# Reordering the layernorm, transpose and projection work of a macaron layer's first stage

### What is the reference?

```
x = x + 0.5 * layernorm(x) @ sign(Wf).T
u = layernorm(x)
xc = silu(causal_conv4(u @ Wx.T));   z = u @ Wz.T          # 2048 features each
b, c = xc @ Wb.T, xc @ Wc.T;  dt = softplus(xc @ Wdt.T + b_dt)
y = ssd_scan(xc, b, c, dt, a) + d * xc                      # 8 heads, state 64
x = x + (groupnorm(y) * silu(z)) @ Wout.T
x = x + 0.5 * layernorm(x) @ sign(Wf).T
```

### What was edited?

The piece of work for one chunk is split into four: load and first layernorm (`p1a1_ln1`), transpose and FFN (`p1a1_t1f1`), second layernorm (`p1a1_ln2`) and its transpose (`p1a1_t2`). The loop over output tiles becomes a function of a range of tiles. The recording order of a pair is then new; every operation is still recorded once, with the buffers it had.

```diff
-        def p1a1_chunk(b, c):
+        def p1a1_ln1(b, c):
...
             dma("pool", v_x0.rearrange("p (a b) -> p a b", a=NT_A), x_view,
                 [], [kx0])
             layernorm(v_x0, kx0, v_utm, kut, par)
+
+        def p1a1_t1f1(b, c):
...
             dma("sp", x1_view, v_x1.rearrange("p (a b) -> p a b", a=NT_A),
                 [kx1], ["sp_x1"])
-            layernorm(v_x1, kx1, v_utm, kut, par)
-            transpose_u(v_utm, kut, v_ufm, kuf, CH_A)
+
+        def p1a1_ln2(b, c):
+            par = c % 2
+            layernorm(v_x1p[par], f"x1b_{par}", v_utmp[par], f"utm_{par}", par)
+
+        def p1a1_t2(b, c):
+            par = c % 2
+            transpose_u(v_utmp[par], f"utm_{par}", v_ufmp[c % 4],
+                        f"ufm_{c % 4}", CH_A)
...
-            p1a1_chunk(b, 0)
-            p1a1_chunk(b, 1)
-            for cp in range(NCH_B):
+
+            def wxwz(cp, ot_lo, ot_hi, b=b):
                 T0 = cp * CH_B
-                if cp + 1 < NCH_B:
-                    p1a1_chunk(b, 2 * cp + 2)
-                    p1a1_chunk(b, 2 * cp + 3)
...
-                for ot in range(KI):
+                for ot in range(ot_lo, ot_hi):
...
+            p1a1_ln1(b, 0)
+            p1a1_ln1(b, 1)
+            p1a1_t1f1(b, 0)
+            p1a1_t1f1(b, 1)
+            p1a1_ln2(b, 0)
+            p1a1_ln2(b, 1)
+            p1a1_t2(b, 0)
+            p1a1_t2(b, 1)
+            if NCH_B > 1:
+                p1a1_ln1(b, 2)
+                p1a1_ln1(b, 3)
+            for cp in range(NCH_B):
+                if cp + 1 < NCH_B:
+                    p1a1_t1f1(b, 2 * cp + 2)
+                    p1a1_t1f1(b, 2 * cp + 3)
+                    p1a1_ln2(b, 2 * cp + 2)
+                    p1a1_ln2(b, 2 * cp + 3)
+                    p1a1_t2(b, 2 * cp + 2)
+                    if cp + 2 < NCH_B:
+                        p1a1_ln1(b, 2 * cp + 4)
+                    if _PH >= 3:
+                        wxwz(cp, 0, 2)
+                    p1a1_t2(b, 2 * cp + 3)
+                    if cp + 2 < NCH_B:
+                        p1a1_ln1(b, 2 * cp + 5)
+                    if _PH >= 3:
+                        wxwz(cp, 2, KI)
+                elif _PH >= 3:
+                    wxwz(cp, 0, KI)
```

More of the change, by code:

```diff
@@ L431, in transpose_u @@
                              in_=bank[:, kt * 128:(kt + 1) * 128]))
-        def p1a1_chunk(b, c):
+        def p1a1_ln1(b, c):
             T0 = c * CH_A
             par = c % 2
[L436 to L439, removed]
+            v_x0, v_utm = v_x0p[par], v_utmp[par]
+            kx0, kut = f"x0_{par}", f"utm_{par}"
             x_view = bass.AP(dx.tensor, (b * L + T0) * D,
@@ L444, in p1a1_chunk @@
             layernorm(v_x0, kx0, v_utm, kut, par)
+        def p1a1_t1f1(b, c):
+            T0 = c * CH_A
+            par = c % 2
+            v_x0, v_x1 = v_x0p[par], v_x1p[par]
+            v_utm, v_u1f = v_utmp[par], v_u1fp[par]
+            kx0, kx1 = f"x0_{par}", f"x1b_{par}"
+            kut, ku1 = f"utm_{par}", f"u1f_{par}"
             transpose_u(v_utm, kut, v_u1f, ku1, CH_A)
@@ L482, in build_program @@
             p.op("dve", [], ["halo"], emit=lambda e: e.memset(halo[:], 0.0))
-            p1a1_chunk(b, 0)
-            p1a1_chunk(b, 1)
-            for cp in range(NCH_B):
+            def wxwz(cp, ot_lo, ot_hi, b=b):
                 T0 = cp * CH_B
-                if cp + 1 < NCH_B:
-                    p1a1_chunk(b, 2 * cp + 2)
-                    p1a1_chunk(b, 2 * cp + 3)
-                if _PH < 3:
-                    continue
-                for ot in range(KI):
+                pp = cp % 2
+                ku2a, ku2b = f"ufm_{2 * pp}", f"ufm_{2 * pp + 1}"
+                for ot in range(ot_lo, ot_hi):
                     bi = ot % 4
                     bank, bkey = psum[bi], PS[bi]
-                    pp = cp % 2
-                    ku2a, ku2b = f"ufm_{2 * pp}", f"ufm_{2 * pp + 1}"
                     def wxmm(e, ot=ot, bank=bank, pp=pp):
```

### Where does the old version spend its time?

The page is one execution under the profiler, slowest core; times in us unless marked ns, Lnnn a source line. Parts: engine busy times, 40 slices in busy tenths (PEclk is TensorE's granted clock), DMA queues, the critical chain, the costliest instruction groups (busy, mean ns, idle before and its releaser), DMA issues.

```text
span 7416.9 us, 68789 instructions; the slowest of 8 cores (7362.7 to 7416.9 us)
## 1 busy us (share of the span) xinstructions
PE 4090.2 (55%) x17618; PEld 1934.1 (26%) x17827; DVE 3208.9 (43%) x8603; ACT 1770.9 (24%) x3944; POOL 245.7 (3%) x349
## 2 busy tenths in 40 slices
PE   2344555555455555564556555566555546666776
PEld 1111222222122222222333333333333312222222
DVE  2244444445444444443443444433443345555554
ACT  0022222222222222220221222211222122333232
POOL 0000000000000000000000000000000010000000
PEclk9967777779677777786666666666665567766676
DMA  2201111111011111111211111211122132222221
GB/s 33 37 23 29 34 34 34 35 34 51 17 34 34 35 34 34 30 53 35 52 49 35 35 47 42 49 35 35 37 52 47 28 85 86 88 83 83 84 90 54
DMA packets 341890, 342.42 MB, mean 46 GB/s; under 512 B 145761, under 2 KB 276970, under 8 KB 341506
## 3 DMA queue, kind: packets, MB, share of 16 engines
q1 hardware_dynamic: 296034, 201.64, 9.6%
q0 software_dynamic: 45472, 136.37, 7.5%
HBM read 189.09 MB, written 150.99 MB: 46 GB/s over the span
## 4 chain that ended last, share of the span: by engine, by line
PE 37%; DVE 25%; issue 16%; ACT 13%; DMA 7%; DVEq 2%; ACTq 0%; SPq 0%; POOL 0%; POOLq 0%
PE pb L502 5%; PE pb L553 5%; PE pb L454 4%; PE pt L422 4%; PE pb L722 4%; PE pb L806 3%; PE pb L739 3%; DVE G L429 3%; DVE G L875 3%; ACT G L409 3%; PE pb L1108 2%; PE pt L336 2%; DVE G L1051 2%; ACT dumpA L362 2%; ACT dumpA L885 2%
## 5 line engine op out<-in xcount | busy, mean ns | idle before, releaser
L422 PE MATMUL pt<-identc,G 128*128 128x128 bf16 x1536 | 375.3, 255 | 988.3 <-ACT G L409 787.7
L553 PE MATMUL pb<-G,slotB 128*128 128x512 bf16 x2048 | 515.3, 397 | 428.8 <-ACT xpB L511 242.4
L429 DVE COPY G<-pt 128x128 bf16<-128x128 bf16 x1536 | 344.6, 224 | 587.2 <-PE pt L422 433.2
L1074 PE MATMUL pb<-slotB,G 128*128 128x512 bf16 x2015 | 527.7, 429 | 31.8 <-DVE acc_a L1031 29.1
L362 ACT ACTIVATE dumpA<-G 128x512 bf16<-128x512 bf16 x384 | 241.4, 629 | 1162.2 <-DVE G L464 622.2
L502 PE MATMUL pb<-G,slotA 128*128 128x512 bf16 x2048 | 514.5, 396 | 0.0
L1108 PE MATMUL pb<-wS,G 128*128 128x512 bf16 x992 | 303.9, 481 | 370.3 <-DVE G L429 369.9
L817 ACT ACTIVATE G<-pb,colT 128x128 bf16<-128x128 f32 x512 | 188.2, 367 | 1310.1 <-PE pb L806 1272.7
L422 PEld LDWEIGHTS pt<-identc,G 128*128 128x128 bf16 x1536 | 153.6, 103 | 1231.0 <-issue 1229.6
L553 PEld LDWEIGHTS pb<-G,slotB 128*128 128x128 bf16 x2048 | 188.3, 100 | 753.9 <-issue 585.4
L875 DVE TENSOR_SCALAR_CACHE_REDUCE G<-pb 128x256 bf16<-128x256 f32 x512 | 217.2, 424 | 328.8 <-ACT dumpA L885 197.5
(11 more groups left out here) (160 smaller groups left out, 6160.5 us busy)
## 6 DMA issues: line engine op xcount, KB each, us to landing
sp_xc<-G SPq DMA_DIRECT2D x64, 512.0 KB, 2.9
sp_z<-G POOLq DMA_DIRECT2D x64, 512.0 KB, 3.7
G<-sp_xc SPq DMA_DIRECT2D x64, 512.0 KB, 5.0
sp_y<-G POOLq DMA_DIRECT2D x64, 512.0 KB, 5.9
G<-sp_y SPq DMA_DIRECT2D x128, 256.0 KB, 4.1
G<-sp_z POOLq DMA_DIRECT2D x128, 256.0 KB, 3.8
out<-G SPq DMA_DIRECT2D x64, 512.0 KB, 3.1
G<-x POOLq DMA_DIRECT2D x32, 512.0 KB, 8.3
```

Source lines behind the costliest of these rows:

```text
L422: emit=lambda e, tt=tt, kt=kt, bank=bank: e.transpose(bank[:, kt * 128:(kt + 1) * 128], src[:, tt * D + kt * 128:tt * D + (kt + 1) * 128], ...
L429: e.tensor_copy(out=dst[:, kt * chunk + tt * 128:kt * chunk + (tt + 1) * 128], in_=bank[:, kt * 128:(kt + 1) * 128]))
L553: last = e.matmul(bank[:], slotB[:, k * INNER + ot * 128:k * INNER + (ot + 1) * 128], u2_rhs(k, pp), start=(k == 0), stop=(k == KD - 1))
L1074: last = e.matmul(bank[:], v_gy[:, k * CH_A + tt * 128:k * CH_A + (tt + 1) * 128], slotB[:, k * D + nh * 512:k * D + (nh + 1) * 512], star ...
```

### What were the times without the change?

| | us |
|---|---|
| time, median of 2 runs | 7394.59 (7394.28 to 7394.9) |
| time of the profiled execution | 7418.42 |
| span of its slowest core | 7416.9 |
| TensorE matmul busy | 4090.2 (55%) |
| VectorE busy | 3208.9 (43%) |
| ScalarE busy | 1770.9 (24%) |
| 1600 to 2200 us: TensorE, VectorE, ScalarE busy | 314.35, 268.32, 165.40 of 600 |
| granted TensorE clock there | 0.77 of full speed |

### What did the forecast say?

The prediction took a TensorE, VectorE, ScalarE chain through each chunk as the bound, with no engine full. Net 21 us in 12 periods (252) plus 37 in 2 (74) sum to 326 us saved, giving 7070 us, range 6970 to 7190.

### Faster or slower?

Run time went down by 4.8%.

The changed kernel takes 7044.71 us (median of 11 runs, 7009.9 to 7087.64), the kernel before beside it 7401.51 us (median of 10). The ratio is 0.9517, 95% interval 0.9488 to 0.9547: 357 us less by the medians, 4.8% faster.

The account below looks back on a forecast made before the run.

Parts of the forecast that it names:

- What bounds the stage: First stage: the chain TensorE, VectorE, ScalarE through each 256-token chunk, no engine full, TensorE busy about half.
- A pair's start: Last Wz matmul's end to first ScalarE copy of the next Wx result: 65 us in, 37 sooner than 102.
- the 27: In-order queues before the first Wx copy: two second layernorms, one chunk's copies and the next first layernorm, 27 us.
- one chunk's second layernorm would run under the other chunk's work: Within a pair of chunks: one second layernorm is hidden under the other chunk's work; no separate size given.
- The time given back after two tiles: Second insertion ahead of the third tile's copy: 15 us lost plus 1 for an added table load, so 16.
- The last start of each sequence: The 2 periods without a following layernorm: 37 us gained in each, 74 together.
- The opening of each sequence: The opening pairs of chunks: gain about nothing.
- The sum: Whole first stage: 252 us from 12 periods and 74 from 2, together 326 us gained.
- The strongest case against a gain: Output tiles: new gaps drop TensorE's clock, 2.3 us more in each of 256 tiles, about 7670 us; chance of slower 0.03.

Follow-up runs that it names:

- the split removed: Changed kernel with the second chunk's last transposes and second early layernorm recorded ahead of all 16 output tiles instead of after two; 6946.07 us, ratio 0.9373.

### Why was the prediction right, and where its terms were off?

**The main cause.** TensorE stood idle while one chunk's layernorm ran on VectorE and ScalarE, four times in each pair of chunks: 21.85 us for x and the first layernorm, 10.35 for the second chunk's, and 9.17 for each of the two second layernorms. The changed order lets much of this run under other work. Transposes waited 988.3 us in all before (core 6) and 420.7 after (core 3), with busy times almost the same. The new order within a pair alone (both FFNs, then both second layernorms) took 0.9563 of the time before, some 324 us off; the early start of the first layernorms alone took 0.9708 (216 us off), and loading x early alone 0.9867 (99 us off). So the layernorms' latency is the cause, the load's a part of it, and the pairing the larger half of the change.

**What bounds the stage** was said rightly: a chain through three engines, none of them full. 345 us were gained in this stage on core 3, and the rest of the kernel took 4075.9 us on that core before and after.

**A pair's start**, from the end of the last Wz matmul to ScalarE's first copy of a Wx result of the new pair, was forecast as 65 us instead of 102: 38 for both chunks' transposes and FFNs, then 27 for what stands ahead of the copy in the in-order queues. In the steady period read from the changed kernel it took 63.1: the FFNs ended 35.2 us in (1221.45 to 1256.68) and the queues took 27.9. The method, counting each queue item by item, carried the forecast, but the 27 was added up wrongly: three layernorms of 8.1 us and 5.0 of copies make 29.3, not 27. The measured 27.9 is less than these items in a row, since VectorE's sums of one second layernorm (from 1263.47) ran beside ScalarE's scaling of the other (from 1263.71). It was also said that one chunk's second layernorm would run under the other chunk's work. Only ScalarE's part of the sums did, under the other chunk's transposes (from 1240.28); VectorE began its part at 1257.39, after both FFNs, whose last steps stand ahead in its queue. What the pairing saves is that the second FFN no longer waits for the first chunk's second layernorm, and that the two such layernorms then overlap each other and the transposes.

**The time given back after two tiles**, forecast as 15 us plus 1 for a table load, held: the copy of the third tile came 19.64 us after that of the second, where it was 6.02 before, and the silu of that tile with its table load made the next gap 6.97 instead of 5.27, 15.3 us together. Part of it could be saved: the kernel in which the same work stands ahead of all tiles spent 10 to 11 us more in each steady start instead, and took 0.9373 of the time before, where the changed one took 0.9517.

**The last start of each sequence**, where no further layernorm follows, was put at 37 us, the figure of the other starts, although that figure counts a layernorm in. It measured 53 us from the last tile to the first copy (1387.19 to 1440.12) instead of 102, 49 gained, and the tiles behind it then gave back 7 to 10 us where nothing was forecast: the second chunk's transposes still stand between them.

**The opening of each sequence** came out near the forecast by luck. The opening pair was put at about nothing and the first start after it at 37 us. In the first sequence the opening pair gained 18.7 us (the next pair's first transposes began at 405.77 instead of 424.46), and the start after it only 19.6 (62.1 us instead of 81.8), as its two first layernorms have no tiles to run under. Together that is 38.3 us; in the second sequence it was 32.9. With the pairing alone the first sequence gained 48.1 there: what the changed kernel adds at this place is one more layernorm, that of the following pair, ahead of the first tile.

**The sum**, forecast 326 us, was 370 on core 6. Over the stage's 14 starts on that core:

| part | forecast us | measured us |
|---|---|---|
| ten steady starts (103.2 us on average before, 62.4 after) | 370 | 408 |
| the last start of each sequence | 74 | 97 |
| the opening of each sequence | 74 | 71 |
| given back between the tiles, 12 pairs with an inserted layernorm | -192 | -190 |
| given back between the tiles, the other pairs | 0 | -17 |

So the steady start was the term sized too small, by some 4 us in each, and what the 12 pairs give back was sized rightly.

**The strongest case against a gain**, that the new gaps would put TensorE at its lower clock level for all tiles and make about 7670 us, didn't come: over the whole stage core 3 was granted 0.76 of full speed (0.78 before), and core 6 0.82 (0.78 before). But the cores differed. The trace of the changed kernel by stretches (PEclk is the third value from the end), core 3, then core 0 of the same die, then core 6:

```profile
960.00:1450.00 490.00, 328.34 (x1138) 123.26 (x1138) 239.46 (x584) 157.14 (x286) 11.96 (x16) 0.70 0.13 37
1450.00:1940.00 490.00, 321.55 (x1143) 121.60 (x1142) 243.92 (x605) 149.68 (x282) 14.72 (x20) 0.71 0.15 40
```

```profile
960.00:1450.00 490.00, 298.60 (x1164) 118.29 (x1168) 246.56 (x610) 161.13 (x292) 11.98 (x16) 0.82 0.12 37
1450.00:1940.00 490.00, 280.77 (x1125) 112.92 (x1130) 245.00 (x613) 159.29 (x302) 14.75 (x20) 0.81 0.15 41
```

```profile
960.00:1450.00 490.00, 300.12 (x1166) 118.89 (x1170) 245.93 (x610) 161.00 (x292) 11.95 (x16) 0.82 0.13 37
1450.00:1940.00 490.00, 285.89 (x1121) 113.91 (x1127) 245.33 (x610) 156.38 (x299) 14.72 (x20) 0.80 0.16 41
```

Core 3 ended the stage at 2955.3, core 0 at 2925.0 and core 6 at 2930.5. The stage gained 362 to 384 us on six cores, and 344 and 345 on cores 2 and 3. The forecast of 7070 us and the median of 7044.71 differ by 25; the medians of the two kernels differ by 357, which is 13 less than the 370 of core 6. Single runs of the kernel before span 7382.09 to 7473.28 us and those of the changed one 7009.9 to 7087.64, so these 13 us are not explained.

**The table load.** The Trainium skill, page "ScalarE: Activation LUTs", section "What ACT_TABLE_LOAD costs", puts a switch of sets at about 1283 ns of load and about 1380 ns of drain, 2.66 us. The trace agrees on the load (1.28 us in every row, 1283 ns mean). Of the drain nothing shows in these rows: the last VectorE step of tile 0 ended at 1288.73, the load began at 1288.86 and silu at 1290.16, and tile 1's copy came 1.34 us later than the 5.26 us pace. The load ahead of the layernorm's own two small ScalarE steps (at 1305.60) lay between the sums and the scaling, and so on the way to tile 2's copy as well.

### What carries over to other kernels?

Where no engine is full, count the waits of the one that should be, row by row, and ask which can run under another tile's work; two halves of a reordering that each hide the same wait don't add up. Work inserted in a pipelined loop of tiles can cost more than the same work ahead of the loop: here a layernorm and a chunk's transposes cost 15 to 16 us behind two tiles and 10 to 11 ahead of them. The forecast is made by writing down each queue in order after the change, and each kind of period, first and last included, gets a sum of its own.

### What was not expected of the hardware?

In one execution of one program the cores of one die had different clocks for most of a stage. In the changed kernel cores 2 and 3 had 0.70 to 0.77 up to 2430 us, while the six others, cores 0 and 1 of the same die among them, had 0.80 to 0.83; cores 2 and 3 ended the stage at 2953.3 and 2955.3 us, the others between 2925.0 and 2935.0. In the kernel before it was cores 4 and 5, with 0.68 to 0.72 up to 2740 us where the others had 0.75 to 0.78, and there it did not show in the time: they ended the stage at 3305.9 and 3300.1 us, the others between 3289.8 and 3309.4. So the lower clock went with some 20 to 30 us in the tighter order, and with nothing that shows in the old one. It can take a whole die as well: in the kernel with the early load alone, die 0 had 0.697 over the whole span and die 1 0.732, with median spans of 7283.2 and 7263.8 us; with the split removed both had 0.747 and 6929.9 and 6933.3 us. What sets this was not found. A gain of 350 us is clear of such spread; the 99 us of the early load alone are known only to within 45 us either way.
